# Four tiles mixed on VectorE instead of three, and the first half of the positions ahead of a shared gate

**Profiler page.** The page is one execution under the profiler, slowest core; times in us unless marked ns, Lnnn a source line. Parts: engine busy times, 40 slices in busy tenths (PEclk is TensorE's granted clock), DMA queues, the critical chain, the costliest instruction groups (busy, mean ns, idle before and its releaser), DMA issues.

```text
span 224.9 us, 5438 instructions
## 1 busy us (share of the span) xinstructions
PE 212.7 (95%) x1784; PEld 160.3 (71%) x1785; DVE 118.5 (53%) x341; ACT 92.9 (41%) x208; POOL 78.0 (35%) x116
## 2 busy tenths in 40 slices
PE   8999999998999999999999999999999999999870
PEld 7899776776765567666777777777777777787750
DVE  2799345454559799535435435435435435441672
ACT  5863476566741731316544323323323323321031
POOL 7700117661120002133444444444444443241061
PEclk9999999999999999999999999999999999999996
DMA  6999746554468910110221121121221231012944
GB/s 194 366 365 328 257 135 185 156 179 131 131 203 242 367 43 3 47 47 23 68 74 49 58 81 47 61 78 47 67 73 47 58 82 47 23 47 58 317 157 149
DMA packets 20102, 28.63 MB, mean 127 GB/s; under 512 B 2002, under 2 KB 16563, under 8 KB 20083
## 3 DMA queue, kind: packets, MB, share of 16 engines
q1 hardware_dynamic: 17684, 21.82, 30.5%
q0 software_dynamic: 2400, 6.56, 9.5%
HBM read 22.74 MB, written 5.64 MB: 126 GB/s over the span
## 4 chain that ended last, share of the span: by engine, by line
PE 46%; DMA 3%; DVE 2%; POOL 1%; issue 1%; ACT 0%; SPq 0%; DVEq 0%
PE ps_lo L1185 24%; PE ps_hi L1207 14%; PE ps_hi L1194 3%; PE ps_hi L1172 2%; DMA gath<-y_rows 2%; DMA y_rows<-yb,dest 1%; POOL rstd L539 1%; DVE stats L1035 1%; PE ps_hi L1376 1%; DVE hT_acc L1028 0%; DVE hT_acc L1042 0%; PE ps_lo L1376 0%; PE ps_lo L1371 0%; SPq L421 0%; ACT diag L687 0%
## 5 line engine op out<-in xcount | busy, mean ns | idle before, releaser
L1185 PE MATMUL ps_lo<-w,xT 128*128 x200 | 63.2, 459 | 0.3 <-ACT xT L659 0.3
L881 DVE TENSOR_TENSOR work<-ps_lo,scratch 128x352 f32<-128x352 f32 x50 | 23.9, 520 | 51.0 <-PE ps_lo L1185 51.0
L1185 PEld LDWEIGHTS ps_lo<-w,xT 128*128 128x128 f32 x200 | 37.7, 189 | 18.0 <-issue 0.6
L510 POOL DMA_INDIRECT gath<-h_rows,idx x25 | 24.4, 976 | 62.5 <-PE ps_hi L1172 41.4
L1207 PE MATMUL ps_hi<-w2s,hidT 128*128 x150 | 36.4, 379 | 0.0
L518 POOL DMA_INDIRECT y_rows<-yb,dest x25 | 24.7, 987 | 26.1 <-DVE yb L896 26.1
L1207 PEld LDWEIGHTS ps_hi<-w2s,hidT 128*128 128x128 f32 x150 | 26.7, 191 | 2.7
L659 ACT ACTIVATE xT<-ps_hi 128x256 f32<-128x256 f32 x25 | 9.6, 383 | 46.2 <-PE ps_hi L1172 46.2
L1233 PE MATMUL ps_lo<-h1T,w 128*128 128x384 f32 (+1 forms) x72 | 25.5, 493 | 0.3 <-DVE work L907 0.3
L571 ACT ACTIVATE scratch<-ps_lo 36x576 f32<-36x576 f32 x32 | 20.7, 645 | 11.9 <-PE ps_lo L1109 11.5
L665 ACT ACTIVATE work<-work 128x352 f32<-128x352 f32 x25 | 12.4, 497 | 19.2 <-DVE work L889 19.2
(11 more groups left out here) (177 smaller groups left out, 324.4 us busy)
## 6 DMA issues: line engine op xcount, KB each, us to landing
w<-in_w SPq DMA_DIRECT2D x16, 352.0 KB
scratch<-in_b SPq DMA_DIRECT2D x2, 1408.0 KB, 9.0
gath<-y_rows SPq DMA_DIRECT2D x9, 256.0 KB, 4.9
w2s<-in_w SPq DMA_DIRECT2D x8, 256.0 KB
gath<-in_wp_T SPq DMA_DIRECT2D x2, 864.0 KB, 7.4
gath<-in_wp_T SPq DMA_DIRECT2D x6, 272.0 KB, 4.2
h_rows<-resid SPq DMA_DIRECT2D x9, 128.0 KB, 2.1
gath<-in_wp_T SPq DMA_DIRECT2D x6, 144.0 KB, 4.9
```

What stands on the lines that cost most here:

```text
L510: nc.gpsimd.indirect_dma_start(out=xg[:, r % 2, :], out_offset=None, in_=h1_dram, in_offset=bass.IndirectOffsetOnAxis(ap=idx[:, r:r + 1], ...
L881: v.tensor_tensor(dst, ps_lo[:, u * 2 + i, 0:HID], b13[:, bass.ds(e * H2 + i * HID, HID)], ALU.add).then_inc(done, 1)
L1185: last = mm(ps_lo[:, u * 2 + i, 0:HID], xT[:, u, c * P:(c + 1) * P], w13[:, c, bass.ds(e * H2 + i * HID, HID)], start=(c == 0), stop=(c == ...
```

**Timings so far.**

| | before |
|---|---|
| median of 3 runs | 226.93 us (226.79 to 227.97) |
| profiled execution, own time | 226.93 us |
| profiled execution, span | 224.9 us |
| mean granted TensorE clock | 0.991 |
| TensorE matmuls, busy | 212.7 us (95%) |
| VectorE, busy | 118.5 us (53%) |
| ScalarE, busy | 92.9 us (41%) |
| GpSimd, busy | 78.0 us (35%) |

**Task.**

```python
# x: 32 images, cut into 36 patches of 768 numbers each: 1152 tokens; D = 256, H = 352, E = 8, top 2
h = patches @ W.T + b
h = layernorm(h + sigmoid_attention(h))                       # 16 heads of 16, causal, within an image
scores = softmax(h @ gate_w.T); idx = top2(scores + gate_b)   # per token
w = scores[idx]
y = sum over the 2 chosen experts e of w_e * (silu((h@w1_e + b1_e) * (h@w3_e + b3_e)) @ w2_e + b2_e)
z = silu((h@sw1 + sb1) * (h@sw3 + sb3)) @ sw2 + sb2           # shared expert, every token
out = layernorm(h + y + z)
```

**Patch.** Tiles 3 and 5 are now mixed by VectorE and tile 4 is summed by TensorE, so that four tiles are mixed and five are summed. The banks and the start of the sums follow. Apart from that, the first nine of the eighteen `positions` operations are issued before the gate of unit 4 and no longer after it.

```diff
-    MIXED = (0, 1, 4)
+    MIXED = (0, 1, 3, 5)
     SUMMED = [t for t in range(NT) if t not in MIXED]
...
-            banks = [ps_hi[:, 2], ps_lo[:, 0], ps_lo[:, 1], ps_hi[:, 1], ps_hi[:, 0], ps_hi[:, 3]]
+            banks = [ps_hi[:, 2], ps_lo[:, 0], ps_lo[:, 1], ps_hi[:, 1], ps_hi[:, 0]]
             return banks[SUMMED.index(t)][:, 0:D]
...
             find_slots()
+            positions(0)
             shared_gate(4)
-            positions(0)
             positions(1)
             shared_gate(5)
...
             down(R - 1, (R - 1) % 2)
             shared_up(UNITS - 1)
-            begin_sum(SF)
+            begin_sum(SF + 1)
             pe.wait_ge(y_ready, SF + R - 1)
-            begin_sum(SF + 1)
-            pe.wait_ge(y_ready, SF + R)
             begin_sum(SF + 2)
```

**Effect.** Run time went up by 0.82%.

The changed kernel takes 229.08 us (median of 9 runs, 228.32 to 229.78) against 227.14 us for the kernel before in the same comparison (9 runs, 226.66 to 227.97). The ratio is 1.0082 with a 95% interval of 1.0061 to 1.0103, which is 1.9 us slower (1.4 to 2.3 us). The profiled execution of the changed kernel took 228.27 us by its own time, that of the kernel before 226.93 us.

A forecast was written before the change was run, and what follows sets the result against it. TensorE was taken to bound the middle; in the tail the read-back, then VectorE's statistics row, then GpSimd. Pause 1.0 plus tail 0.7 made 1.7 us at most on 226.93; 1.6 was taken, 228.5 us, range 227.5 to 229.2.

The forecast's parts named there:

- The pause ahead of unit 6 of the shared expert: Middle: nine positions ahead of gate 4 make it end near 84.2 us, so TensorE stands still for 1.0 us.
- Nothing later takes it up: After unit 6: TensorE's queue, index list and gathers all move by the 1.0 us, with no later wait absorbing it.
- The strongest way in which the kernel would not have become slower: Before the loop a gather or shared tile gives the pause back, tail costs part of 0.7: 227.2 us; within 0.5% chance 0.25.
- The tail: VectorE's row before tile 5 is aggregated: one more mixed tile adds 1.0 us, less a 0.27 us wait, about 0.7 remain.
- The rule behind the term: Tail: GpSimd's second batch starts once tile 5 is aggregated at 216.91 us; its third follows just behind at 218.62.
- The sum: Whole kernel: 1.0 + 0.7 = 1.7 us at most on 226.93; taken as 1.6, giving 228.5 us.

**Why the prediction was right.**

**The result in one sentence.** The kernel became 1.9 us slower (229.08 against 227.14 us), of which about 1.0 us is a pause of TensorE in the shared expert, made by nine VectorE operations that were put ahead of the gate TensorE needed next, and about 0.6 us is one more combine (the two operations by which VectorE weights and adds a tile) in VectorE's row at the end. With the move of the nine `positions` alone the kernel took 228.22 against 227.42 us; with the mixing of tiles 3 and 5 alone, tile 4 going back to TensorE, it took 227.96 against 227.42.

**The pause ahead of unit 6 of the shared expert: forecast 1.0 us, traced 0.97.** The step was that the gate had been 0.55 us early for TensorE, and that nine operations of about 1.5 us in all ahead of it make TensorE wait for the rest. With the move alone unit 6 began 7.69 us after a fixed row of the router stage, before it was 6.72. With only three operations ahead of the gate it stayed 6.72, and at the end of the expert loop the delay was 0.09 us, so it is the part beyond the slack that costs. The kernel's time then was 227.56 against 227.42 us; its ratio, 0.9981 to 1.0021, would by itself also allow the 0.3 us of a cost in proportion.

**"Nothing later takes it up": right.** The last result of the expert loop came 127.16 us after that row of the router stage before, and 128.22 us after it both with the move alone and with the whole change. The 1.06 us are the pause and 0.09 us more, which are told below. The strongest way in which the kernel would not have become slower, that a gather waited anyway, did not happen: between the router and the last expert tile TensorE had only short waits besides, 0.4 us for a sum of VectorE and 0.3 us for a copy of ScalarE, both the same before and after.

That TensorE's queue cannot pass the waiting matmul and do later work first was taken for granted. In the changed kernel TensorE stood still and kept its order: `slot_tokens` began 2.69 us behind the start of unit 6, and 2.58 before. The Trainium skill, page "TensorE: Matmul & The Clock Gate", section "Architectural detail: the array is 16× 32×32, not 1× 128×128", says that the queue reorders only so far that it can pull weight loads ahead of matmuls in flight, and that VectorE's queue is strictly first in, first out. The trace agrees for both: VectorE's gate, whose inputs were ready, waited behind nine operations, and in the kernel before the weight load of unit 6 started at 83.02 us, 0.21 us ahead of its matmul.

**The tail: forecast 0.7 us, measured 0.6 (0.2 to 1.0) with the mixing alone.** The term was one combine more, 1.0 us, less the 0.27 us for which VectorE had waited for TensorE's sum of tile 3. The traces bear it out: from VectorE's statistics of tile 2 to its aggregation of tile 5 it took 3.53 us before, 3.48 and 3.49 in the other two kernels that mix tiles 0, 1 and 4, and 4.18 and 4.22 in the two that mix tiles 0, 1, 3 and 5. That is 0.65 to 0.74 us more. The rule behind the term was that GpSimd's second batch starts when tile 5 is aggregated and the third follows right behind, so that VectorE's row up to tile 5 counts. The order held: GpSimd's third batch came 1.63 us after the second before, and 1.64 us with the change. With all six tiles mixed the kernel took 2.2 us more than before (229.49 against 227.42; VectorE's row up to tile 5 took 9.74 us and not 7.51), while TensorE stood idle for 4.76 us ahead of its sums. The Trainium skill, page "Perfetto Trace Analysis", section "GPSIMD Engine Instruction", advises to time GpSimd by the spacing of starts and not by the spans; the two spacings here are starts.

**What the prediction gave no room to.** Ahead of that stretch VectorE's row has another wait, 0.50 us before, for TensorE's sum of tile 2, and that one hangs on when the tile's rows have landed, 5.23 us after the first read-back was issued. The sum took this wait as it stood. In the other four executions that sum tile 2 the landing came after 4.07 to 5.58 us, and the row from the first combine to the statistics of tile 2 followed it: 3.22 us at 4.07, 3.67 at 5.02, 3.80 at 5.23, 3.95 at 5.31 and 4.04 at 5.58. The 4.07 belongs to the changed kernel: the waits for the sums of tiles 2 and 3 were both gone, and from the last result of the loop to GpSimd's second batch it took only 0.15 us longer than before (13.47 against 13.32). The 5.31 belongs to the mixing alone: a wait of 0.66 us remained, and the stretch took 0.76 us longer (14.08). So one pair of profiles put the cost of the mixing at 0.15 us and another at 0.8, and only the repeated timing of that part alone gave 0.6. Why the rows landed when they did stays open.

**The sum.** The forecast of 228.5 us was 0.6 us under the 229.08 measured. Of this 0.2 us is the base, 226.93 us over three runs and 227.14 over nine, 0.1 us was taken off the sum of 1.7 us without a term for it, and the rest is that the change cost 1.9 us and not 1.7. The traced terms, 1.06 us and 0.65 to 0.74, make 1.7 to 1.8 us, within the measured 1.4 to 2.3, so whether anything is missing in the sum stays open.

**What to carry to other kernels.**

Work moved forward on a helper engine is free only up to the time by which the next result of that engine was early for the bottleneck engine; read this slack from the two rows (end of the gate, start of its reader) and compare it with the duration of what is moved. Take the reader's weight load as its start where TensorE reads: here the gate was 0.55 us early for the matmul, and 0.34 us for the weight load ahead of it. On an engine whose results are reduced in order, moving a job onto it costs the job's duration less the waits that fall away with it (1.0 less 0.27 us here), even though the engine is only half busy over the span (53%). A wait that stays in the row and ends with a transfer, as that for tile 2, moves by itself: time the part alone several times before believing the difference between two profiles.

**What I had not expected of the hardware.**

- When TensorE waits, the first weight load of the next group is not hidden any more. Before, the weight load of unit 6 started 0.21 us ahead of its matmul and the eight matmuls took 2.74 us. Whenever the gate came last, both started together and the eight took 2.83 to 2.85 us, also with three positions ahead of the gate, where the matmul started on time. That is 0.09 to 0.11 us for each such wait, and it makes up the difference between the pause of 0.97 and the delay of 1.06 us.
- After that point the runs were alike to a hundredth: from the router row to the last result of the loop it was 127.16 us in three executions (before, mixing alone, all six mixed), and 128.22 in two (the move alone, the whole change), with 127.25 where three positions stood ahead of the gate. The scatter of the kernel's time, over a microsecond in its runs, comes from elsewhere in these executions: the router row itself lay between 76.51 and 77.52 us, and the landing of tile 2's rows between 4.07 and 5.58 us after the first read-back was issued.
